# The MLP's token shift: two transposes through PSUM, or two transfers of rows inside SBUF

### What does this kernel compute?

```python
def shift_token(t):
    t1, t2 = jnp.split(t, 2, axis=-1)
    t2 = jnp.pad(t2, ((0, 0), (1, 0), (0, 0)))[:, :-1]
    return jnp.concatenate([t1, t2], axis=-1)

def _layer(x, wqkv, qs, ksc, wo, lg, lb, w1, b1, w2, b2):
    ...
    x = x + o @ wo
    h = shift_token(x)
    mu = h.mean(-1, keepdims=True)
    var = h.var(-1, keepdims=True)
    h = (h - mu) / jnp.sqrt(var + 1e-05) * lg + lb
    h = h @ w1 + b1
    a, g = jnp.split(h, 2, axis=-1)
    h = a * jax.nn.gelu(g, approximate=False)
    x = x + h @ w2 + b2
    return x
```

### What does the change do?

The four steps `x_turn`, `x_lo`, `x_hi`, `turn_h` are gone. `xres[z]` becomes the first half of a wider tile `rows[z]`, whose second half is `moved[z]`. A new step of SyncE, `h_shift`, copies partitions 0 to 126 of `xres` to partitions 1 to 127 of `moved` (2 KB a partition) and the last partition's first three blocks to partition 0, one block on. `ln_stats` and `ln_apply` of the MLP read each row by a strided access, 64 channels of `xres` and 64 of `moved`, now from SBUF instead of PSUM. The wait for the former MLP's `resid` moves from `x_turn` to `turn_hn`. The three lists of orders are laid anew throughout (their numbers are left out here, as are the dropped semaphores).

```diff
@@ -99,7 +99,7 @@
 
 def mlp_steps(z, layer):
 
-    s = [(n, z, layer, 0) for n in ("x_turn", "x_lo", "x_hi", "resid_bias", "turn_h")]
+    s = [(n, z, layer, 0) for n in ("h_shift", "resid_bias")]
     s += ln_steps(z, layer, "h")
     s += [(n, z, layer, 0) for n in ("turn_hn", "ln_affine")]
     s += [(n, z, layer, j) for j in range(CHUNKS) for n in ("up_g", "gelu", "up_a", "gate")]
...
         xnew = [sb(f"xnew{z}", [P, BLK, D]) for z in range(2)]
-        xres = [sb(f"xres{z}", [P, BLK, D]) for z in range(2)]
+        rows = [sb(f"rows{z}", [P, 2 * BLK * D]) for z in range(2)]
+        xres = [r[:, 0:BLK * D].rearrange("p (m d) -> p m d", m=BLK) for r in rows]
+        moved = [r[:, BLK * D:2 * BLK * D].rearrange("p (m d) -> p m d", m=BLK) for r in rows]
         outb = [sb(f"outb{z}", [P, BLK, D]) for z in range(2)]
...
                             load(z, (2 * count.section + (4 if z == 0 else 3)) % SEQS)
+                    elif name == "h_shift":
+
+                        sp.wait_ge(s_h_shift, 32 * count.nth("h_shift", n - 1))
+                        sp.wait_ge(s_wo_add, count.nth("wo_add", 4 * (n - 1 + count.first)))
+                        sp.dma_start(moved[z][1:P, :, :], xres[z][0:P - 1, :, :]).then_inc(s_h_shift, 16)
+                        sp.dma_start(moved[z][0:1, 1:BLK, :], xres[z][P - 1:P, 0:BLK - 1, :]).then_inc(s_h_shift, 16)
...
-                    elif name == "x_turn":
-
-                        pe.wait_ge(s_wo_add, count.nth("wo_add", 4 * (n - 1 + count.first)))
-                        pe.wait_ge(s_resid, count.so_far("resid"))
-                        for m in range(BLK):
-                            last = turn(pM[:, 0, m * P:(m + 1) * P], xres[z][:, m, :], ident)
-                        last.then_inc(s_x_turn, 1)
-                    elif name == "turn_h":
-                        pe.wait_ge(s_x_lo, count.so_far("x_lo"))
-                        pe.wait_ge(s_x_hi, count.so_far("x_hi"))
-                        pe.wait_ge(s_gate, count.so_far("gate"))
-                        for m in range(BLK):
-                            last = turn(pM[:, 1, m * P:(m + 1) * P], hM[:, m * P:(m + 1) * P], ident)
-                        last.then_inc(s_turn_h, 1)
                     elif name == "turn_hn":
                         pe.wait_ge(s_ln_apply, count.so_far("ln_apply"))
+                        pe.wait_ge(s_resid, count.so_far("resid"))
                         for m in range(BLK):
...
-                    elif name == "x_lo":
-                        act.wait_ge(s_x_turn, count.so_far("x_turn"))
-                        copy(hM[0:D // 2, :], pM[0:D // 2, 0, :]).then_inc(s_x_lo, 1)
...
-                def halves(a):
-                    return a.rearrange("p (a h f) -> p a h f", a=2, h=HEADS)
+                def token_rows(z, kind, m):
+
+                    if kind == "o":
+                        return xres[z][:, m, :]
+                    own = rows[z][:, m * D:m * D + D // 2]
+                    return bass.AP(own.tensor, own.offset, [own.ap[0], [BLK * D + D // 2, 2], own.ap[1]])
+
...
-                    elif name == "x_hi":
-                        dve.wait_ge(s_x_turn, count.so_far("x_turn"))
-                        v.tensor_copy(hM[D // 2:D, 1:T],
-                                      pM[D // 2:D, 0, 0:T - 1]).then_inc(s_x_hi, 1)
                     elif name == "ln_stats":
                         kind = arg
                         dve.wait_ge(s_ln_apply, count.nth("ln_apply", n - 2))
                         if kind == "h":
-                            dve.wait_ge(s_turn_h, count.so_far("turn_h"))
+                            dve.wait_ge(s_h_shift, 32 * count.so_far("h_shift"))
                         if kind == "o":
                             dve.wait_ge(s_resid, count.so_far("resid"))
-                        src = {"h": pM[:, 1, :].rearrange("p (m d) -> p m d", m=BLK), "o": xres[z]}[kind]
-                        for m in range(BLK):
-                            ins = v.bn_stats(stats[:, n % 2, m, :], src[:, m, :])
+                        for m in range(BLK):
+                            ins = v.bn_stats(stats[:, n % 2, m, :], token_rows(z, kind, m))
                         link(ins)
                         for m in range(BLK):
                             last = v.bn_aggr(mv[:, n % 2, m, :], stats[:, n % 2, m, :])
...
-                        src = {"h": pM[:, 1, :].rearrange("p (m d) -> p m d", m=BLK), "o": xres[z]}[kind]
                         dst = {"h": hn, "o": outb[z]}[kind]
                         for m in range(BLK):
-                            last = v.tensor_scalar(dst[:, m, :], src[:, m, :], mv[:, n % 2, m, 0:1],
+                            to = dst[:, m, :].rearrange("p (k f) -> p k f", k=2) if kind == "h" else dst[:, m, :]
+                            last = v.tensor_scalar(to, token_rows(z, kind, m), mv[:, n % 2, m, 0:1],
                                                    rstd[:, n % 2, m:m + 1], ALU.subtract, ALU.mult)
...
             v.memset(hT[D // 2:D, 0:1], 0.0)
-            v.memset(hM[D // 2:D, 0:1], 0.0)
+            for z in range(2):
+                v.memset(moved[z][0:1, 0, :], 0.0)
```

More of the change, by code:

```diff
@@ L330, in build @@
         hT = sb("hT", [P, T])
-        hM = sb("hM", [P, T])
         hn = sb("hn", [P, BLK, D])
@@ L438, in build @@
         s_tok_evac = semaphore("s_tok_evac")
-        s_turn_h = semaphore("s_turn_h")
         s_turn_hn = semaphore("s_turn_hn")
@@ L446, in build @@
         s_up_g = semaphore("s_up_g")
-        s_x_turn = semaphore("s_x_turn")
-        s_x_lo = semaphore("s_x_lo")
-        s_x_hi = semaphore("s_x_hi")
         s_turn_xn = semaphore("s_turn_xn")
@@ L452, in build @@
         s_v_next = semaphore("s_v_next")
+        s_h_shift = semaphore("s_h_shift")
         s_v_shift = semaphore("s_v_shift")
@@ L574, in section @@
                     sp.wait_ge(s_v_next, 16 * count.so_far("v_next"))
+                    sp.wait_ge(s_h_shift, 32 * count.so_far("h_shift"))
+                    sp.sem_inc(s_h_shift, 32 * count.rest("h_shift"))
                     sp.sem_inc(s_v_shift, 16 * count.rest("v_shift"))
@@ L794, in section @@
                     pe.sem_inc(s_turn_x, count.rest("turn_x"))
-                    pe.sem_inc(s_turn_h, count.rest("turn_h"))
                     pe.sem_inc(s_turn_hn, count.rest("turn_hn"))
@@ L798, in section @@
                     pe.sem_inc(s_up_a, count.rest("up_a"))
-                    pe.sem_inc(s_x_turn, count.rest("x_turn"))
                     pe.sem_inc(s_down, count.rest("down"))
@@ L941, in section @@
                     act.sem_inc(s_shift_lo, count.rest("shift_lo"))
-                    act.sem_inc(s_x_lo, count.rest("x_lo"))
                     act.sem_inc(s_ln_affine, count.rest("ln_affine"))
@@ L1137, in section @@
                     dve.sem_inc(s_shift_hi, count.rest("shift_hi"))
-                    dve.sem_inc(s_x_hi, count.rest("x_hi"))
                     dve.sem_inc(s_ln_stats, count.rest("ln_stats"))
```

### What does the profiler show before the change?

The page is one execution under the profiler, slowest core; times in us unless marked ns, Lnnn a source line. Parts: engine busy times, 40 slices in busy tenths (PEclk is TensorE's granted clock), DMA queues, the critical chain, the costliest instruction groups (busy, mean ns, idle before and its releaser), DMA issues.

```text
span 1774.7 us, 44220 instructions
## 1 busy us (share of the span) xinstructions
PE 1586.3 (89%) x15505; PEld 1087.4 (61%) x15505; DVE 1270.3 (72%) x3157; ACT 1231.9 (69%) x3719; POOL 924.4 (52%) x964
## 2 busy tenths in 40 slices
PE   3689997999989999999989999899999999988885
PEld 2356665666666666666666666676666766656563
DVE  3566876768776778668878688767787688765663
ACT  1277766867688677876678676786778766776672
POOL 1663765446563486346665366543864366632441
PEclk9999999999999999999999999999999999999998
DMA  3110101001110010101111011100101011100100
GB/s 113 24 22 8 31 19 32 22 12 27 31 34 11 18 39 16 37 8 25 34 28 23 10 25 34 28 17 16 37 19 34 8 28 28 34 16 14 25 20 12
DMA packets 41762, 45.31 MB, mean 26 GB/s; under 512 B 7586, under 2 KB 26572, under 8 KB 41548
## 3 DMA queue, kind: packets, MB, share of 16 engines
q1 hardware_dynamic: 41548, 42.49, 10.0%
HBM read 8.92 MB, written 4.19 MB: 7 GB/s over the span
## 4 chain that ended last, share of the span: by engine, by line
PE 71%; DVE 14%; ACT 6%; issue 6%; POOL 2%; DMA 0%; SPq 0%; PEldq 0%; PEld 0%; DVEq 0%; ACTq 0%; POOLq 0%
PE pQ L667 11%; PE pO L776 7%; PE pT L763 6%; PE pO L789 6%; PE pS L755 6%; PE pM L654 5%; PE pM L641 5%; PE pM L648 5%; PE pQ L675 5%; PE pT L784 3%; PE pQ L684 2%; PE pQ L693 2%; PE pS L745 2%; ACT probs L925 2%; DVE rs L1062 2%
## 5 line engine op out<-in xcount | busy, mean ns | idle before, releaser
L1242 POOL TENSOR_TENSOR rot<-rot,rs 128x512 f32<-128x512 f32 x256 | 324.5, 1272 | 396.3 <-DVE rs L1062 396.0
L925 ACT ACTIVATE probs<-pS,nmx 128x128 f32<-128x128 f32 x1024 | 362.4, 383 | 5.3 <-DVE nmx L1114 5.0
L1251 POOL TENSOR_TENSOR rot<-rot,rnorm 128x512 f32<-128x512 f32 x256 | 263.9, 1042 | 173.8 <-ACT rnorm L883 172.2
L667 PE MATMUL pQ<-wqkv_s,hT 128*128 128x512 f32 x512 | 265.3, 617 | 11.6 <-ACT hT L835 5.0
L1059 DVE TENSOR_TENSOR rot<-pQ,tab_c 128x512 f32<-128x512 f32 x256 | 175.6, 686 | 76.9 <-ACT sq L877 76.4
L925 ACT ACTIVATION_READ_ACCUMULATOR probs<-pS,nmx 128x1 f32 x1024 | 228.3, 223 | 0.0
L877 ACT ACTIVATE sq<-pQ 128x512 f32<-128x512 f32 x256 | 154.0, 602 | 103.2 <-PE pQ L667 102.5
L835 ACT ACTIVATE probsT<-pT 128x512 f32<-128x512 f32 x256 | 153.2, 599 | 79.7 <-PE pT L763 79.5
L1114 DVE TENSOR_REDUCE nmx<-pS 128x4 f32<-128x512 f32 x256 | 170.8, 685 | 45.3 <-PE pS L755 43.8
L1062 DVE TENSOR_TENSOR rs<-pQ,tab_s 128x256 f32<-128x256 f32 x512 | 191.0, 415 | 0.0
L763 PEld LDWEIGHTS pT<-cst,probs 128*128 128x128 f32 x1024 | 114.4, 141 | 106.7 <-issue 86.2
(11 more groups left out here) (131 smaller groups left out, 3143.4 us busy)
## 6 DMA issues: line engine op xcount, KB each, us to landing
v_even<-v_odd SPq DMA_DIRECT2D x224, 128.0 KB, 2.3
xin<-in_L_attn_x_dram SPq DMA_DIRECT2D x17, 256.0 KB, 3.0
out_dram<-outb SPq DMA_DIRECT2D x16, 256.0 KB, 3.0
wqkv_s<-in_L_ffn_wqkv_dram SPq DMA_DIRECT2D x2, 768.0 KB
cst<-const_dram SPq DMA_DIRECT2D x1, 960.0 KB, 4.6
w_s<-in_L_ffn_w_dram SPq DMA_DIRECT2D x2, 341.0 KB
wo_s<-in_L_ffn_wo_dram SPq DMA_DIRECT2D x2, 256.0 KB
w_s<-in_L_ffn_w_dram SPq DMA_DIRECT2D x4, 64.0 KB
```

The source lines that it names most:

```text
L667: mm(pQ[:, a, :], hT[:, m * P:(m + 1) * P], wqkv_s[:, layer, a * INNER:(a + 1) * INNER], start=True, stop=True).then_inc(s_proj, 1)
L925: last = activation(probs[:, (n - 1) % 2, h, :], pS[:, (n - 1) % 2, h * P:(h + 1) * P], ACT.Exp, bias=nmx[:, (n - 1) % 2, h:h + 1], accum_ ...
L1242: g.tensor_tensor(rot[:, slot, a, :], rot[:, slot, a, :], rs[:, slot, a, :], ALU.add).then_inc(s_rope_add, 1)
L1251: g.tensor_tensor(x, x, scale, ALU.mult).then_inc(s_qk_scale, 1)
```

### How long did it take before?

| | |
|---|---|
| time, median of 3 | 1777.17 us |
| the profiled execution: time / span | 1776.48 / 1774.7 us |
| PE busy | 1586.3 us, 89% of the span |
| DVE busy | 1270.3 us, 72% |
| ACT busy | 1231.9 us, 69% |
| POOL busy | 924.4 us, 52% |
| DMA queue of the transfers | 10.0% of 16 engines' span |
| chain that ended last | PE 71%, DVE 14%, ACT 6%, issue 6%, POOL 2% |
| mean granted clock of TensorE | 0.993 |

### What did the forecast say?

TensorE was taken to bound the kernel, busy 1586.3 us of 1774.7. From 1777 us: minus 40 for transposes, 3 for idle time, 2 for copies, plus 1 for the chain, 6 for normalization, giving 1739 us, range 1722 to 1762.

### Did it help?

New time over old: 1.199, so slower.

The kernel took 2129.45 us after the change (2128.8 to 2133.2) against 1776.65 us before, a ratio of 1.199 (95% interval 1.197 to 1.201): 353 us slower. The profiled execution has a span of 2127.0 us at a mean granted TensorE clock of 0.902, where before had 1774.7 us at 0.993.

The account below looks back on a forecast made before the run.

Parts of the forecast that it names:

- The transfer lands in 2.3 us, as the nearest row does: Added MLP transfers: priced from the row nearest in kind, 2.3 us from issue to landing, against 1.9 us the old way.
- A longer chain in the MLP costs little, since two other threads run beside it: In the MLP's own chain: a wait costs little as long as TensorE has other steps to do; no separate size.
- Removed transposes save 40 us of PE time: On in-order TensorE: 256 back-to-back transposes go, saving their busy time of 20.2 and 19.9 us, minus 40 us.
- The chain of the MLP hardly grows by transfers that land in 2.3 us: 1 us in all: In the MLP's chain: 64 added transfers hardly change it except at the kernel's end, where nothing hides it, plus 1 us.
- The normalization from SBUF takes 640 ns instead of 403, 30 us of VectorE in all: MLP normalization: 128 slower SBUF reads cost VectorE 30 us and lengthen the wait before `turn_hn`; plus 6 us in the sum.
- The order can shift a few us either way: In the newly laid order of steps: a shift of a few us either way, with no term in the sum.
- The strongest way to lose: `v_even` transfers held back behind the shift in SyncE's queue, 1787 us: SyncE's `h_shift` delays `v_even`, so value matmuls wait: 1.5 us in each of 32 MLPs, 48 us; chance of slower 0.07.

### Why was the prediction wrong?

The main cause of the 353 us: the copy of 127 partitions runs on one DMA engine of 16 (share 0.07) and lands 13.6 us after its issue, and in each of 32 MLPs the in-order VectorE stands some 10 us before it (324.9 us in all). With nothing changed but that copy cut into 112 and 15 partitions, the kernel took 1786.63 us instead of 2129.45; with one copy of 128 partitions, which leaves out the shift, it took 1769.28.

The gain was sized too high as well. Even with the transfers left out altogether, and with them the shift, the kernel took 1765.79 us, over the 1739 that were forecast and over the range of 1722 to 1762. So the failed landing explains the loss, and not the whole distance to the forecast.

Point by point:

- *The transfer lands in 2.3 us, as the nearest row does.* This step failed and decided the outcome: it was 13.6 us. The nearest row, the copy of `v_odd` to `v_even`, has 64 partitions; kind, queue and the 2 KB a partition were alike, but 64 is 16 x 4 and 127 has no divisor up to 16 but 1. The DMA share during the copy was 0.07, against 0.93 for copies of 64 partitions.
- *A longer chain in the MLP costs little, since two other threads run beside it.* Failed too. The threads share in-order engines: VectorE's wait holds back the evictions and reductions of all three. PE went from 188 us not busy to 495. With the order of before, which puts the statistics 11 to 18 steps behind the shift instead of 1 to 13, the kernel was only 16 us faster (2113.63 against 2129.45).
- *TensorE's clock* was left out of the sum. Around nearly every stall the granted clock was 0.50 for 10 to 14 us (1.2 GHz; the same 32 matmuls took 1.92 us there and 1.04 us at 2.4 GHz). Between the uncut copy and the one cut at 112, PE's busy time for the same instructions differs by 70.3 us: a fifth of the loss. The Trainium skill, TensorE: Matmul & The Clock Gate, "What's actually happening", says that the gate's default is throttled and that activity releases it; the trace agrees, as the clock fell in a stretch of 10 us in which PE was busy for 2.5.
- *Removed transposes save 40 us of PE time.* Right as work, but most of it isn't seen in the time. With the transfers left out altogether the kernel took 1765.79 us, only 10 us under the runs of before beside it, where the sum of the forecast was 38. PE was busy 24.1 us less (1562.2 against 1586.3), so the matmuls that are left took 16 us longer. They ran more at half clock (PE was busy there for 42.5 us against 16.3, mean clock 0.984 against 0.993); half of the difference, an estimate, is 13 us. PE's idle time grew by 15.6 us: before the transposes of the normalized rows it waited 22.2 us instead of 4.9, and 12.4 us of waits went away with the dropped steps.
- *The chain of the MLP hardly grows by transfers that land in 2.3 us: 1 us in all.* As three transfers, of 112 partitions, 15 and the wrapped row, they cost 20.8 us (1786.63 against 1765.79 without transfers). With one copy of 128 partitions, unshifted, beside the wrapped row it was 3.5 us (1769.28, one run), and VectorE waited 9.0 us for them in place of 23.2. So the term was too small for any shift by one that was tried, and nearly right for a copy that lands as the forecast had it.
- *The normalization from SBUF takes 640 ns instead of 403, 30 us of VectorE in all.* The sign held; in the changed kernel it took 560 ns, 20.5 us in all. The 640 was a mean over unequal ones: half of those 64 took 341 ns or less, the longest 2250. How much of the lost gain is this, how much the new order, how much the clock wasn't separated.
- *The order can shift a few us either way.* With the transfer cut at 112 the new order was 16.4 us faster than the old one (1786.63 against 1803.01), with the uncut one 15.8 us slower. It isn't the cause.
- *The strongest way to lose: `v_even` transfers held back behind the shift in SyncE's queue, 1787 us.* It looked at the right queue, but not at the cause: PE's weight loads waited 6.2 us for `v_even` in all, 9.0 us before the change.

### What carries over to other kernels?

A shift by one partition makes a copy of n - 1 partitions, and in the copies inside SBUF measured here the divisors of that number, not its bytes, set the landing: 112 and 15 are better than 127, though the change was still 10.5 us slower than the kernel before with them. A row of another transfer prices a new one only if their partition counts divide alike. When a step on an in-order engine gets a new thing to wait for, price it as a wait of that engine, times its count, plus the clock that TensorE loses: between the cut at 112 and the uncut copy 301.7 us more of VectorE's waiting cost 342.8 us. Other threads hide such a wait only as far as that engine has work of theirs before it.

### What did the runs show of the hardware that was not expected?

The next transfer on the queue pays too. In the changed kernel SyncE's issue of the small transfer behind the 127-partition one took 4.24 us at the median (0.52 to 4.37), against 0.54 us for the same transfer behind those cut at 112. It hardly bore on the time: SyncE's own steps are 1% of the chain that ended last.

The normalization reads SBUF faster than PSUM, unless GpSimd works at the same time. From PSUM one took 398 to 411 ns; from SBUF the median is 340 ns and the longest 1308. The shortest, median and longest ns of one, after the change from SBUF, and in the kernel before from PSUM (`hn`) and from SBUF (`outb`):

```profile
L1001 DVE TENSOR_SCALAR hn<-rows,mv,rstd x128: 332/340/1308, 154.3 to 2103.8; 128x128 f32<-128x128 f32 x128
...
L1016 DVE TENSOR_SCALAR hn<-pM,mv,rstd x128: 398/402/411, 143.4 to 1751.8; 128x128 f32<-128x128 f32 x128
...
L1016 DVE TENSOR_SCALAR outb<-xres,mv,rstd x64: 315/341/2250, 286.1 to 1770.8; 128x128 f32<-128x128 f32 x64
```

In the changed kernel the 56 of `hn` during which GpSimd ran nothing took 332 to 346 ns, and each of the 41 over 500 ns overlapped a GpSimd operation. From PSUM 118 of 128 overlapped one, and none took over 411 ns. The timeline of the kernel after shows four of them, 2.35 us in all instead of 4 x 0.34, over a GpSimd operation of 1.27 us:

```profile
154.34 2.35 DVE L1001 TENSOR_SCALAR hn<-rows,mv,rstd 128x128 f32<-128x128 f32 x4 [0.31 <-POOL rstd L1192]
154.83 1.27 POOL L1220 TENSOR_TENSOR xb<-rows,b_s 128x512 f32<-128x512 f32 x1
```

The excess is 1.0 us, less than the 1.27 us of that operation; a GpSimd copy of 0.61 us also overlaps them. The Trainium skill, Trainium Architecture — The Big Picture, "What this means for kernel authors", says that VectorE and GpSimd share a port pair in SBUF by an exclusive lock; the trace agrees with it, though no run here took GpSimd's operation away.
